# Sixteen transposes of the identity at the heads of eleven kinds of TensorE unit, in the ten partial rounds of a four-stream transformer kernel

**Profile.** One profiled execution on the slowest core, in us unless ns is written; L12 is line 12 of the kernel. 1 busy time (PEld: TensorE's weight loads), 2 busy tenths in 40 slices (PEclk: granted clock), 3 DMA queues, 4 the chain that ended last, 5 costly groups with the idle time before them and its releaser, 6 DMA issues.

```text
span 3366.0 us, 61815 instructions
## 1 busy us (share of the span) xinstructions
PE 3047.4 (91%) x20480; PEld 2183.1 (65%) x20480; DVE 2441.8 (73%) x5890; ACT 2200.7 (65%) x6084; POOL 1661.0 (49%) x1741
## 2 busy tenths in 40 slices
PE   4678999999999999999999999999999999988764
PEld 2455776666777766667677766667676766665543
DVE  4355778778777777788777787787777877866543
ACT  2345777767676767676777777676777776765532
POOL 1033555555545455555555555555454555554522
PEclk9789999999999999999999999999999999999877
DMA  2000111111111101111111111111111111110000
GB/s 69 21 18 19 23 24 29 31 30 24 31 25 23 31 23 31 31 24 31 30 26 23 25 29 31 30 25 31 25 23 25 29 31 31 24 23 20 13 15 10
DMA packets 113643, 88.64 MB, mean 26 GB/s; under 512 B 27274, under 2 KB 112692, under 8 KB 113332
## 3 DMA queue, kind: packets, MB, share of 16 engines
q1 hardware_dynamic: 113332, 84.68, 11.1%
HBM read 9.17 MB, written 4.19 MB: 4 GB/s over the span
## 4 chain that ended last, share of the span: by engine, by line
PE 52%; DVE 24%; POOL 10%; issue 5%; ACT 5%; DMA 3%; SPq 1%; DVEq 0%; POOLq 0%; ACTq 0%
DVE negmax L860 10%; POOL rn L625 6%; PE bank L1196 5%; PE bank L1180 5%; PE bank L1069 5%; PE bank L1088 4%; PE bank L1124 4%; PE bank L1134 4%; PE bank L1204 3%; DVE rawA L941 3%; PE bank L1188 3%; PE bank L1016 3%; POOL rawQ L620 2%; PE bank L1158 2%; PE bank L1151 2%
## 5 line engine op out<-in xcount | busy, mean ns | idle before, releaser
L696 ACT ACTIVATE probs<-bank 128x512 f32<-128x512 f32 (+1 forms) x1024 | 478.1, 573 | 205.9 <-PE bank L1069 205.4
L860 DVE TENSOR_REDUCE negmax<-bank 128x2 f32<-128x512 f32 (+1 forms) x896 | 564.8, 682 | 45.3 <-PE bank L1048 27.0
L576 POOL TENSOR_TENSOR veps<-moments,eps_tile 128x2 f32<-128x2 f32 x192 | 37.6, 196 | 938.5 <-DVE moments L809 938.5
L620 POOL TENSOR_TENSOR rawQ<-rawQ,rawP 128x512 f32<-128x512 f32 x256 | 347.4, 1357 | 182.0 <-DVE rawP L927 153.3
L625 POOL TENSOR_TENSOR rn<-ss,minus_half 128x16 f32<-128x16 f32 x128 | 425.1, 3321 | 7.6 <-DVE ss L934 7.5
L1124 PE MATMUL bank<-wqkv_sb,hS 128*128 128x512 f32 x768 | 379.4, 612 | 4.7 <-ACT hS L657 1.7
L1069 PE MATMUL bank<-qT,kT 128*128 128x256 f32 x2048 | 341.6, 301 | 27.7 <-issue 14.0
L1069 PEld LDWEIGHTS bank<-qT,kT 128*128 128x128 f32 x2048 | 278.6, 193 | 98.1 <-ACT qT L679 42.2
L596 POOL TENSOR_SCALAR_AFFINE_SELECT probs<-probs 128x256 f32<-128x256 f32 x512 | 231.5, 480 | 220.4 <-ACT probs L696 217.4
L954 DVE TENSOR_REDUCE negmax<-bank 128x2 f32<-128x384 f32 (+1 forms) x384 | 221.2, 595 | 129.5 <-PE bank L1151 115.5
L1088 PE MATMUL bank<-probs,V 128*16 128x256 f32 (+1 forms) x4096 | 249.7, 358 | 30.1 <-ACT probs L696 27.5
(11 more groups left out here) (158 smaller groups left out, 7797.4 us busy)
## 6 DMA issues: line engine op xcount, KB each, us to landing
kT<-rawC SPq DMA_DIRECT2D x256, 128.0 KB, 2.6
kT<-rawP SPq DMA_DIRECT2D x128, 256.0 KB, 3.9
xin<-x SPq DMA_DIRECT2D x32, 128.0 KB, 2.2
out<-xout SPq DMA_DIRECT2D x32, 128.0 KB, 2.2
V<-Y SPq DMA_DIRECT2D x32, 63.5 KB
V<-XY SPq DMA_DIRECT2D x32, 63.5 KB
wqkv_sb<-wqkv SPq DMA_DIRECT2D x1, 1536.0 KB
w_sb<-w SPq DMA_DIRECT2D x1, 682.0 KB
```

What stands on the lines that cost most here:

```text
L620: nc.gpsimd.tensor_tensor(cosine2[:, l, n, :], cosine2[:, l, n, :], two_in_P0[:, l, n, :], ALU.add)\
L696: nc.scalar.activation(dst, src, ACT.Exp, scale=SCALE0 if k == ATTN0 else SCALE1)\
L860: nc.vector.reduce_max(negmax[:, k, t, h0:h0 + nh], tile(u)[:, :].rearrange("p (h k) -> p h k", h=nh), AX.X, negate=True).then_inc(has_emp ...
```

**Old kernel.**

| | us |
|---|---|
| median of 3 runs | 3358.2 (3350.9 to 3362.2) |
| profiled execution: its own time / its span | 3367.7 / 3366.0 |
| PE busy / PEld busy | 3047.4 / 2183.1 |
| DVE busy / ACT busy / POOL busy | 2441.8 / 2200.7 / 1661.0 |

**Computes.**

```python
x = x + _L0_attn_ref(_layernorm(x), Wq, Wk, Wv, Wu)         # 16 heads of 8, no mask
x = x + _L0_ffn_ref(_layernorm(x), w1, b1, w2, b2)          # 128 -> 512 -> 128, relu
x = x + _L1_attn_ref(_layernorm(x), wq, wk, wv, wo)         # 16 heads, rotary, causal, output projection
x = x + _L1_ffn_ref(_layernorm(x), wqkv[2], q_scale[2], k_scale[2], wo[2], ...)
# _L1_ffn_ref is itself two layers of: shift tokens, qkv 128 -> 1536, l2norm, rotary,
# 8 heads of 64 with a band of 64 keys, projection; then shift, layernorm, gated gelu FFN (HID 341)
```

**Patch.** A unit whose kind is in the new list, and only its part 0 where it has several, gets sixteen transposes of the 128x128 identity at its head, when the round is one of 0 to 4 or 32 to 36. They wait for the unit's own bank alone, ahead of the waits for the unit's operands, and write to the first 128 columns of that bank, which the unit's own work then overwrites. Full rounds are unchanged.

```diff
             pe.wait_ge(staged, 4 * LAYERS)
             mm, turn = nc.tensor.matmul, nc.tensor.transpose
 
+            latest = max(u.stage for pas in passes for u in pas.units)
+            AFTER_A_STOP = ("turn", "shift", "turn_q", "turn_q2", "turn_p", "project1", "project2", "up0", "up2", "down0", "down2")
+
             def unit(u, pas, j):
                 k, l = u.stream, u.stream - LOCAL0
+                if u.kind in AFTER_A_STOP and u.part == 0 and not latest <= pas.first < BATCH:
+
+                    for sem, count in newest(pas, j, free(u)):
+                        pe.wait_ge(sem, count)
+                    for n in range(16):
+                        turn(tile(u)[:, 0:P], ident, ident)
```

**Outcome.** The edit cost 3.4% of the run time.

The kernel takes 3469.3 us (median of 5 runs, 3464.0 to 3475.7) against 3357.6 us before (median of 5, the three runs above among them): the ratio is 1.0335 with a 95% interval of 1.0318 to 1.0353, 111.6 us slower. The profiled execution took 3469.3 us with a span of 3467.5 us.

The account below looks back on a forecast made before the run. In the ten partial rounds PE either waits on a chain through the other engines at a lower clock or is nearly full. 75 us of delay less 30 us of clock return made 45 us slower: 3403 us, range 3350 to 3455.

Parts of the forecast that it names:

- The transposes amount to some 220 us of new PE work: Partial rounds: 115 unit heads, each some 1.9 us warm and 3.7 us cold, add about 220 us of PE work.
- Idle time hides most of it, and some 75 us is left on the path: Idle time right before the heads hides new PE work; some 75 us of 130 us in rounds 4, 32-34 delays the kernel.
- Rounds 4, 32, 33 and 34 carry the loss: These rounds hold 69 heads, 130 us, where PE has little idle time; some 75 us put on the path.
- The sparse rounds about break even: In the sparse partial rounds, the heads were claimed to cost about nothing net.
- The clock returns 30 of 65 us: Partial rounds at both ends: an estimated 65 us lost to the lower clock, of which half may return, 30 us in the sum.
- The strongest way to the other side: All partial rounds: heads fill idle time, clock stays up, 45 of 65 us return against 20 us delay: 3333 us; faster 0.18.

**Why the prediction had the direction right and the size wrong.**

The forecast was 3403 us, 45 us slower, in a range of 3350 to 3455 us; measured are 3469.3 us, 111.6 us slower. The main cause of the 111.6 us is PE (TensorE) time: 67 of the 125 places that got sixteen transposes had no idle PE ahead of them, and there the 1.75 us of a group is delay. With the transposes kept at these 67 places alone the kernel took 98.5 us more than before (ratio 1.0290); kept at the other 58 alone it took what it did before (1.0008). These two make 102.5 us; beside them the kernel before took 3362.6 us, 5 us more than beside the whole change, and the 4 us that are left were not looked into.

- *The transposes amount to some 220 us of new PE work.* Measured 219.4 us, but this is luck, by two errors that cancel: the count was 115 places and is 125 (the ten of the local layers' projection were left out), and a group was put at 1.9 us at the upper clock, where it holds the next unit up by 1.75 us, as its last transpose overlaps the unit's first. The 220 us are 115 times 1.9 us; the 3.7 us named for a group at the lower clock are not in the sum.
- *Idle time hides most of it, and some 75 us is left on the path.* This is the step that failed. With 75 of 220 us left, 145 us had to be hidden; PE's idle time shrank by 69.2 us only (318.6 to 249.4), so 150 us stayed. The forecast said that a group is hidden by idle time right before it, and read that before three kinds of unit near the end, but it gave no sum behind the 75 us. Added up in the trace of the kernel before, with at most 1.75 us at each of the 125 places, such idle time comes to 75 us in all: by this count 75 us was about what could be hidden, and not what would be left. In rounds 32 to 34, 40 of 57 places had under 0.2 us of it.
- *Rounds 4, 32, 33 and 34 carry the loss* (of rounds 0 to 4 and 32 to 36, which got transposes). They do: their delays, net of the clock, are 19, 35, 21 and 15 us, 90 in all. But rounds 2 and 3, put with the sparse ones, lose 11 us more.
- *The sparse rounds about break even.* So rounds 0 and 1 and rounds 35 and 36 do: the delay hardly moves there. The forecast allowed for a clock that falls again in long stops, and the trace shows that: near the end, 7.04 us of idle time were left behind sixteen transposes, and the next unit began at the lower clock.
- *The clock returns 30 of 65 us.* PE's own work became 48.7 us shorter (3047.4 to 2998.7), more than forecast, and time at the lower clock fell from 203.6 to 120.9 us. It comes from the 58 places with idle time: with these alone own work was 53.6 us shorter and time at the lower clock 110.6 us. The 67 others brought the clock nothing (207.1 us at the lower clock); own work was 8.9 us shorter with them all the same, so some 9 us of such a difference is not shown to be the clock's.
- *The strongest way to the other side was 3333 us, with the idle time filled almost wholly.* The nearest to it was transposes at the 22 longest stops alone: 9.4 us faster (0.9974, interval 0.9960 to 0.9988), with 32.7 us less of own work.

In one sum of the two profiled executions (own work is PE's work without the new transposes): 219.4 us of transposes, less 48.7 us of own work, less 69.2 us of idle time, is 101.5 us, the difference of the spans (the timed medians differ by 111.6 us, as the profiled execution of before was 10 us above its median). The forecast's two terms, 75 us left on the path and 30 us returned, measured 150 and 49.

That PE time does the harm, and not the added wait for the bank, is shown by one transpose in place of sixteen at all 125 places: 1.0000 (0.9990 to 1.0010). With thirty-two it took 3643.9 us, one run: 170 to 175 us for the second sixteen against 112 us for the first. Of 213 us more of transposes, the idle time that was left took up 26 us (249.4 to 223.7) and shorter own work 13 us (2998.7 to 2985.8).

The clock's gain in PE's work reaches the end only in part. With the 22 longest stops alone, time at the lower clock fell by 74.3 us (203.6 to 129.3) and own work by 32.7 us, but the time by 9.4 us in the medians and 16.9 us between the two profiled executions, with 43.2 us of transposes put in. Matched instruction by instruction, these two traces have 8 us of delay at the 22 places and 25 us gained at all others. Which of the shorter units end on a wait for another engine was not separated.

The Trainium skill, page "TensorE: Matmul & The Clock Gate", section "HAM oscillation — how this bites in real kernels", puts the cost of a throttled stretch at its length times 1 - 1.2/2.4, so at half of it. By that rule those 74.3 us would be worth an estimated 37 us; the 32.7 us by which own work shrank is near it, and the kernel's time gained a quarter of it by the medians and under half between the profiled executions.

**What to carry to other kernels.**

Filler work on an engine that goes through its units in a fixed order is free only where that engine already stops, for as long as it stops: read the idle time right before each place from the trace, place by place, and not the idle share of a stretch. A rise of the mean clock is no gain by itself: the same mean (0.984 and 0.983) went with no change in time and with a loss of 112 us. Price the filler and what the clock gives back in one account of own work, filler and idle time; with filler at the 22 places of longest idle time this kernel gained 9.4 us, with the 36 places of less idle time added it gained nothing, and the 67 without idle time cost 98.5 us by themselves.

**What the runs showed of the hardware.**

Sixteen transposes of 128x128 hold the next unit up by 1.75 us at the upper clock (2.4 GHz), and by 3.34 us in a group near the end of the kernel that began at the lower clock (1.2 GHz), right after 7.04 us of idle time and two transposes of the next unit. Where sixteen had run ahead of that stop of 7.04 us, the lower clock was there at its end: those two transposes took 0.69 us, against 0.38 us in a stretch without stops. Where the stop left was 2.64 us, ahead of the last softmax's transposes, these ran at the upper clock: with the sixteen at all 125 places they started 0.11 us apart (3435.21, 3435.32), as the timeline of the kernel after shows.

```profile
3430.50 1.91 PE L995 MATMUL bank<-ident_r 128*128 128x128 f32 x16
3435.05 0.33 PE L1176 MATMUL bank<-ident_r,rawP 128*128 128x128 f32 x1 [2.64 <-DVE P L964]
3435.21 0.27 PE L1177 MATMUL bank<-ident_r,P 128*128 128x128 f32 x1
3435.32 0.27 PE L1178 MATMUL bank<-ident_r,P 128*128 128x128 f32 x1
```

In the kernel before, with 4.09 us of idle time ahead of them, the same transposes ran 0.21 us apart:

```profile
3331.93 0.48 PE L1167 MATMUL bank<-ident_r,rawP 128*128 128x128 f32 x1 [4.09 <-DVE P L964]
3332.20 0.42 PE L1168 MATMUL bank<-ident_r,P 128*128 128x128 f32 x1
3332.41 0.42 PE L1169 MATMUL bank<-ident_r,P 128*128 128x128 f32 x1
```

So in the kernel after, this stop hid the sixteen transposes and the work behind it ran at the upper clock.

Transposes alone also raised the clock: the sixteen at 3454.65 us of the kernel after began at the lower clock behind a stop, took 3.50 us, and the twelve FFN matmuls behind them ran in 2.76 us, against 4.50 us in the kernel with the 22 longest stops alone, where no such group stood there. The Trainium skill, page "TensorE: Matmul & The Clock Gate", section "Part 4: PE-mode transpose", says that the clock's upper level does not engage for transposes in PE's transpose mode. If these are such (the profile's rows call them MATMUL), the traces disagree: with groups at the 58 places with idle time alone the mean clock rose from 0.970 to 0.984. The same section gives some 275 ns for one bf16 transpose of 128x128 in a kernel; the 2000 f32 ones here have a median of 273 ns.
